# Graph layer in float32: two PSUM slots for the products instead of three, each half waited for by itself

## The edit

The products get two slots of two banks (YR = 2) instead of three, and tile t uses slot t modulo 2. Each half now has its own wait: the high half of tile t waits for the three high sums of tile t-2 (s_b), the low half for the two low sums of tile t-2 (s_a). Of the two banks that come free, one becomes a second buffer for the transposed rows of a group (hT_ps), used alternately by group. In the window stage the four accumulators are the four halves of the two slots, and the second transpose buffer is the new bank instead of mix_ps. The other buffers (z, u, sum_a, sum_b) keep their ring of three.

```diff
+YR = 2
-        y_ps = [psum(f"y_ps{r}", [P, B, F]) for r in range(RING)]
-        hT_ps = psum("hT_ps", [P, G, P])
+        y_ps = [psum(f"y_ps{r}", [P, B, F]) for r in range(YR)]
+        hT_ps = [psum(f"hT_ps{r}", [P, G, P]) for r in range(2)]
         mix_ps = psum("mix_ps", [P, 512])
-        win_ps = [y_ps[0][:, 0:G, :], y_ps[1][:, 0:G, :], y_ps[2][:, 0:G, :], y_ps[0][:, G:2 * G, :]]
-        hwT_ps = [hT_ps[:, :, :], mix_ps[:, :].rearrange("p (t e) -> p t e", t=G)]
+        win_ps = [y_ps[r][:, b0:b0 + G, :] for b0 in (0, G) for r in range(YR)]
+        hwT_ps = [hT_ps[r][:, :, :] for r in range(2)]
...
-                nc.scalar.activation(z[:, r, 2, :], y_ps[r][:, B // 2, :], ACT.Copy,
+                nc.scalar.activation(z[:, r, 2, :], y_ps[t % YR][:, B // 2, :], ACT.Copy,
...
-                nc.scalar.activation(hT[:, q, :, :], hT_ps[:, :, :], ACT.Copy).then_inc(s_hT_sb, 1)
+                nc.scalar.activation(hT[:, q, :, :], hT_ps[g % 2][:, :, :], ACT.Copy).then_inc(s_hT_sb, 1)
...
             def products(g, q, j):
-                r = (q * G + j) % RING
-                if not is_before(g, 1) or j >= RING:
-                    pe.wait_ge(s_a, g * (2 * G) + 2 * (j - RING + 1))
-                elif j == RING - 1:
-                    pe.wait_ge(s_step, 10)
-                for b0, done in ((B // 2, s_y_high), (0, s_y)):
-                    nc.tensor.matmul(y_ps[r][:, b0:b0 + B // 2, :], hT[:, q, j, :],
+                t = g * G + j
+                for b0, done, summed, sums in ((B // 2, s_y_high, s_b, 3), (0, s_y, s_a, 2)):
+                    if t >= YR:
+                        pe.wait_ge(summed, (t - YR + 1) * sums)
+                    elif t == YR - 1:
+                        pe.wait_ge(s_step, 10)
+                    nc.tensor.matmul(y_ps[t % YR][:, b0:b0 + B // 2, :], hT[:, q, j, :],
                                      w_all[:, b0:b0 + B // 2, :], start=True, stop=True).then_inc(done, 1)
...
-                    mm = nc.tensor.transpose(hT_ps[:, j, :], h[:, q, j, :], ident[:, :])
+                    mm = nc.tensor.transpose(hT_ps[g % 2][:, j, :], h[:, q, j, :], ident[:, :])
```

More of the change, by code:

```diff
@@ L483, in scale_bases @@
                 for b in range(2):
-                    ins = nc.scalar.activation(z[:, r, b, :], y_ps[r][:, b, :], ACT.Copy, scale=mix[:, q, j, b:b + 1])
+                    ins = nc.scalar.activation(z[:, r, b, :], y_ps[t % YR][:, b, :], ACT.Copy, scale=mix[:, q, j, b:b + 1])
                 ins.then_inc(s_z, 1)
@@ L594, in _ @@
             for g in range(NG):
-                mm = nc.tensor.matmul(y_ps[RING - 1][0:HI * G, 0, :],
+                mm = nc.tensor.matmul(y_ps[YR - 1][0:HI * G, 0, :],
                                       hi_hot[:, :, :].rearrange("p v (j g) -> p (v j) g", j=G)[:, :, g],
@@ L637, in _ @@
             pe.wait_ge(s_step, 9)
-            nc.tensor.matmul(y_ps[RING - 1][0:HI, G, 0:LO], same_bin[0:HI * G, :], hist4_sum[:, :],
+            nc.tensor.matmul(y_ps[YR - 1][0:HI, G, 0:LO], same_bin[0:HI * G, :], hist4_sum[:, :],
                              start=True, stop=True).then_inc(s_hist, 1)
@@ L653, in _ @@
                     pe.wait_ge(c_dst, t + 1)
-                    nc.tensor.transpose(hT_ps[:, 0, :], cdst[:, :], ident[:, :]).then_inc(c_row, 1)
+                    nc.tensor.transpose(hT_ps[0][:, 0, :], cdst[:, :], ident[:, :]).then_inc(c_row, 1)
                     pe.wait_ge(c_step, t * 7 + 1)
@@ L739, in window_counts, with add @@
                 nc.vector.tensor_reduce(bad[:, 0:1], falls[:, :], AX_X, ALU.max).then_inc(s_step, 1)
-            def add(acc, r, c, base, first):
-                return nc.vector.scalar_tensor_tensor(out=acc, in0=y_ps[r][:, base, :], scalar=c[:, base:base + 1],
+            def add(acc, t, c, base, first):
+                return nc.vector.scalar_tensor_tensor(out=acc, in0=y_ps[t % YR][:, base, :], scalar=c[:, base:base + 1],
                                                       in1=first, op0=ALU.mult, op1=ALU.add)
@@ L756, in sum_high @@
                     first = sum_b[:, r, :]
-                add(sum_b[:, r, :], r, mix[:, q, j, :], base, first).then_inc(s_b, 1)
+                add(sum_b[:, r, :], g * G + j, mix[:, q, j, :], base, first).then_inc(s_b, 1)
             def sum_low(g, q, j, base):
@@ L768, in sum_low @@
                     first = sum_a[:, r, :]
-                add(sum_a[:, r, :], r, mix[:, q, j, :], base, first).then_inc(s_a, 1)
+                add(sum_a[:, r, :], g * G + j, mix[:, q, j, :], base, first).then_inc(s_a, 1)
             def message(g, n, q, j):
@@ L857, in _ @@
             dve.wait_ge(s_hist, 1)
-            nc.vector.tensor_tensor(hist4[:, :], y_ps[RING - 1][0:HI * G, 0, :], same_tile[0:HI * G, :],
+            nc.vector.tensor_tensor(hist4[:, :], y_ps[YR - 1][0:HI * G, 0, :], same_tile[0:HI * G, :],
                                     ALU.mult).then_inc(s_step, 1)
@@ L864, in _ @@
             dve.wait_ge(s_hist, 2)
-            nc.vector.tensor_copy(hist[:, :], y_ps[RING - 1][0:HI, G, 0:LO]).then_inc(s_step, 1)
+            nc.vector.tensor_copy(hist[:, :], y_ps[YR - 1][0:HI, G, 0:LO]).then_inc(s_step, 1)
             sweep(dve, NG - 1, step, first=1)
@@ L920, in _ @@
                     dve.wait_ge(c_row, t + 1)
-                    nc.vector.tensor_scalar(ceq[:, :], hT_ps[:, 0, :], tile_dst, None, ALU.is_equal).then_inc(c_step, 1)
+                    nc.vector.tensor_scalar(ceq[:, :], hT_ps[0][:, 0, :], tile_dst, None, ALU.is_equal).then_inc(c_step, 1)
                     nc.vector.tensor_scalar(cc[:, 1:2], tile_dst, N - 0.5, None, ALU.is_gt).then_inc(c_step, 1)
```

## The computation

```python
h = jnp.maximum(_layernorm(x, axis=-1), 0.0)
# _L0_gnn_ref, with N = E = 50000, D = F = 128, R = 32, B = 8:
W_rel = jnp.einsum('rb,bdf->rdf', w_comp, weight)
seg = etype * n_nodes + dst
agg = jax.ops.segment_sum(h[src] * norm, seg, num_segments=n_rels * n_nodes)
agg = agg.reshape(n_rels, n_nodes, d_in)
node_repr = jnp.einsum('rnd,rdf->nf', agg, W_rel)
node_repr = node_repr + h_bias + h @ loop_weight
x = x + jax.nn.relu(node_repr)
```

## Where the time went without the edit

| | us |
|---|---|
| median of 3 runs | 1124.59 |
| lowest and highest run | 1123.61, 1126.68 |
| profiled execution, its own time | 1125.08 |
| profiled execution, span | 1123.3 |
| TensorE multiplications busy | 1083.2 (96%) |
| VectorE busy | 1034.3 (92%) |
| ScalarE busy | 945.1 (84%) |
| GpSimd busy | 814.4 (72%) |

### Profiler output for the unedited kernel

One profiled execution on the slowest core, in us unless ns is written; L12 is line 12 of the kernel. 1 busy time (PEld: TensorE's weight loads), 2 busy tenths in 40 slices (PEclk: granted clock), 3 DMA queues, 4 the chain that ended last, 5 costly groups with the idle time before them and its releaser, 6 DMA issues. The chain is left out here.

```text
span 1123.3 us, 24113 instructions
## 1 busy us (share of the span) xinstructions
PE 1083.2 (96%) x5096; PEld 692.8 (62%) x5096; DVE 1034.3 (92%) x4400; ACT 945.1 (84%) x3335; POOL 814.4 (72%) x1381
## 2 busy tenths in 40 slices
PE   4999999999999999999999999999499999999997
PEld 3544444444444444444444444444399999999997
DVE  5499999999999999999999999998689999999995
ACT  3499999999999999999999999997378888888885
POOL 5488888888888888888888888883355555555553
PEclk9999999999999999999999999999799999999999
DMA  2022222222222222222222222221699999999993
GB/s 77 27 63 75 72 65 73 74 71 65 74 74 63 75 72 65 73 74 72 64 74 74 63 75 72 64 74 39 182 278 295 297 298 296 300 296 299 295 300 111
DMA packets 88401, 144.56 MB, mean 129 GB/s; under 512 B 17693, under 2 KB 56926, under 8 KB 88254
## 3 DMA queue, kind: packets, MB, share of 16 engines
q0 software_dynamic: 28224, 76.93, 23.4%
q1 hardware_dynamic: 58366, 65.26, 19.1%
q10 hardware_dynamic: 1664, 0.82, 0.3%
HBM read 91.45 MB, written 51.49 MB: 127 GB/s over the span
## 5 line engine op out<-in xcount | busy, mean ns | idle before, releaser
L609 PE MATMUL y_ps<-w_all,hT 128*128 128x512 f32 x1568 | 703.4, 595 | 0.8 <-ACT hT L537 0.5
L609 PEld LDWEIGHTS y_ps<-w_all,hT 128*128 128x128 f32 x1568 | 283.8, 191 | 312.1 <-issue 287.5
L395 POOL DMA_INDIRECT xg<-x,idx x392 | 399.3, 1019 | 77.2 <-issue 50.8
L484 ACT ACTIVATE z<-y_ps,mix 128x128 f32<-128x128 f32 x784 | 244.7, 363 | 58.4 <-PE y_ps L609 49.5
L743 DVE SCALAR_TENSOR_TENSOR sum_b<-y_ps,mix,sum_b 128x128 f32<-128x128 f32 x784 | 267.7, 341 | 0.0
L369 POOL TENSOR_TENSOR u<-z 128x128 f32<-128x128 f32 x392 | 181.7, 463 | 53.9 <-ACT z L484 27.5
L433 POOL DMA_DIRECT2D out<-res x98 | 75.6, 772 | 134.7 <-DVE res L987 134.7
L743 DVE SCALAR_TENSOR_TENSOR sum_b<-y_ps,mix,z 128x128 f32<-128x128 f32 x392 | 137.1, 350 | 29.5 <-ACT z L480 7.6
L576 ACT ACTIVATE hw<-xw,shift,nrstd 128x128 f32<-128x128 f32 x392 | 161.6, 482 | 2.0 <-DVE shift L978 0.4
L667 PE MATMUL y_ps<-w_loop,hwT 128*128 128x128 f32 x782 | 152.9, 277 | 0.0
L668 PE MATMUL y_ps<-seg,pick 96*128 96x128 f32 x782 | 152.7, 277 | 0.0
(11 more groups left out here) (103 smaller groups left out, 1310.9 us busy)
## 6 DMA issues: line engine op xcount, KB each, us to landing
seg<-msgs SPq DMA_DIRECT2D x391, 96.8 KB, 3.8
msgs<-msg SPq DMA_DIRECT2D x98, 258.0 KB
xw<-x POOLq DMA_DIRECT2D x97, 256.0 KB, 5.4
out<-res POOLq DMA_DIRECT2D x97, 256.0 KB, 4.5
xg<-x,idx POOLq DMA_INDIRECT x392, 2.6
w_all<-weight ACTq DMA_DIRECT2D x1, 512.0 KB
dst_i<-dst ACTq DMA_DIRECT2D x1, 196.0 KB, 3.1
src_all<-src SPq DMA_DIRECT2D x1, 196.0 KB, 3.3
```

What stands on the lines that cost most here:

```text
L395: nc.gpsimd.indirect_dma_start(xg[:, q, j, :], None, x, bass.IndirectOffsetOnAxis(ap=idx[:, q, j:j + 1], axis=0)).then_inc(s_gather[q * G ...
L484: ins = nc.scalar.activation(z[:, r, b, :], y_ps[r][:, b, :], ACT.Copy, scale=mix[:, q, j, b:b + 1])
L609: nc.tensor.matmul(y_ps[r][:, b0:b0 + B // 2, :], hT[:, q, j, :], w_all[:, b0:b0 + B // 2, :], start=True, stop=True).then_inc(done, 1)
```

## On the chip

Slower: a run takes 8.7% more time than it did.

The changed kernel takes 1222.47 us (median; 1220.98 to 1224.71) against 1125.63 us for the kernel before beside it, a ratio of 1.087 with a 95% interval of 1.0857 to 1.0883: 97 us slower. The profiled execution has a span of 1220.0 us. The forecast was 1239 us, from 1185 to 1280.

A forecast was written before the change was run, and what follows sets the result against it. TensorE set the pace at 7.58 us a group; with two slots a loop of 2.8 + 1.69 + 2.8 + 1.47 = 8.76 us would, adding 1.18 us over some 97 groups, +114 us: 1239 us, from 1185 to 1280.

The forecast's parts named there:

- That TensorE set the pace before: Where the change acts, TensorE's multiplications show no idle time; 1266 fill 600 us, so a four-tile group takes 7.58 us.
- That the low half, not the high half, would be late: With two slots, tile 2's low half must wait for tile 0's sums, so its products can only begin at 404.11.
- That in the kernel before the low half of a tile was already through when ScalarE took it: Before the change, tile 2's low half is already through when ScalarE takes it at 404.67.
- That the delay would go round through ScalarE's program order: ScalarE works in order, never idle ahead of the high scaling, so a group's loop takes 8.76 us against 7.58.
- The mis-sized term: ScalarE's low scaling of tile 2 starts 2.8 us after the high scaling of tile 1, in place of 2.07.
- That the second transpose buffer and the new place of the window accumulators would give nothing back: The second transpose buffer removes no visible wait; the window stage keeps four accumulators and two transpose buffers, so nothing returns.
- That the releases might come in time after all, with no slowdown: VectorE moves closer to TensorE, sums come just in time, TensorE's queue sets the end at 1124 us; same 0.04.

## Looking back

### Why the prediction was right, and which term was mis-sized

The cause: with two slots the low half of a tile must wait for the low sums of the tile two before it, and this closes a loop through VectorE, TensorE and ScalarE of 8.62 us for a group of four tiles, against the 7.58 us that TensorE's own work takes; 1.04 us over some 97 groups is 101 us. The edge stage became 100.4 us longer, the window stage behind it 3.7 us shorter, and the kernel went from 1125.63 to 1222.47 us. With the three slots and banks of before, where only the low half's wait was moved one tile closer, it took 1222.7 us, a ratio of 1.0875 (1.0857 to 1.0893) to the kernel before; the change itself has 1.087 (1.0857 to 1.0883). That one wait is enough for all of the loss.

Point by point:

- That TensorE set the pace before: right. Its multiplications had no idle time, and when each half was waited for by itself with three slots, the time stayed (1123.4 against 1122.45 us). With TensorE full, the looser wait gained nothing here.
- That the low half, not the high half, would be late: right. In 600 us of the changed kernel the weight loads waited 205 us for the low sums and 0.5 us for the high sums.
- That in the kernel before the low half of a tile was already through when ScalarE took it: not quite. In the stretch that was read, ScalarE waited 0.20 us for TensorE ahead of that scaling (at 404.67), so the half came only just then. The sum doesn't use this.
- That the delay would go round through ScalarE's program order: right in sort. The parts of the loop were forecast as 2.8 + 1.69 + 2.8 + 1.47 us and measured as 2.73 + 1.69 + 2.73 + 1.47. With one of ScalarE's means moved out of one step of the loop, and the same work in sum, 13 us came back (1210.77 us against 1223.82 us for a kernel with the changed kernel's waits measured beside it), half of the 27 us that the loop alone gives, as another wait, by the rows the one for TensorE, came next.
- The mis-sized term: 2.8 us from a high scaling to the next tile's low scaling, measured as 2.73. Of it 1.51 us, up to the end of the low sums, came true. The rest was put together from a weight load (0.19), two multiplications (0.9) and a tail (0.15) in series; these make 1.24 us, but 1.25 to 1.3 was written and 1.29 went into the sum. The trace shows 1.22 (409.64 to 410.86): 0.06 until the load starts, 1.12 for the load and both multiplications, which are shown starting with it, and 0.04 until ScalarE starts. So TensorE's part was put 0.12 us too high and the two hand-overs, 0.10 us together, were left out; that these nearly cancel was luck, and the larger part of the 0.07 us is the rounding up. Twice 0.07 us a group over 97 groups is 14 of the 17 us by which the forecast of 1239 us was too high; the rest is the shorter window stage.
- That the second transpose buffer and the new place of the window accumulators would give nothing back: close, and an effect of theirs is not shown. With the waits of two slots and the old buffers the kernel took 1223.82 us, a ratio of 1.0898 (1.0871 to 1.0924), which overlaps that of the change. From the first normalised rows to the end of the span, the four profiled kernels with the new layout take 320.2 to 321.3 us and the four with the old one 321.4 to 324.3. So the layout may have given back some 2 us; one profile of each is too little to say.
- That the releases might come in time after all, with no slowdown, the rival that the prediction named: it didn't come true. VectorE did not move closer to TensorE, because the low sums come 1.51 us after ScalarE's high scaling of the next tile both before (402.60 to 404.11) and after (408.13 to 409.64). VectorE's slack rose, from 3% of the stretch to 14%, and didn't help: the sums wait for data, not for their turn.

The Trainium skill says on the page Perfetto Trace Analysis (Optimization Strategy) that one and the same gap, again and again on the engine that should be full, can mean that there isn't room in SBUF or PSUM for the next tile. The trace agrees in the gap: the weight loads of TensorE waited about 1 us for sum_a in the same place of group after group (1.01 us at 409.70; 205 us in 600), and with the waits of three slots this is gone. What counted were the waits and not the room: with three slots in place and only the waits of two, the loads waited the same 205.1 us.

### What to carry to other kernels

Before a buffer is taken from a ring, write down the loop that it closes: who frees the slot, behind which other instructions of that engine, and what must happen on each engine in program order until the next slot is freed. Take the steps of the loop from the timeline and compare their sum with the busy time of the engine that sets the pace; if the loop is longer, the buffer was carrying the difference, even if no wait for it showed. A release by halves shortens the loop (with two slots waited for as a whole the kernel took 1483.18 us, by halves 1222.47). Here it freed the high half, whose wait was 0.5 us in 600, and not the low half, which still waited 205.

### What the runs showed of the hardware

VectorE's message sum (line 777, both inputs in SBUF) took 294 ns on average before, 310 ns in the changed kernel and 452 ns where both low sums were moved ahead of the first high sum. The timeline of that run shows a long one together with GpSimd's sum:

```profile
411.06 0.46 POOL L370 TENSOR_TENSOR u<-z 128x128 f32<-128x128 f32 x1 [0.54 <-ACT z L485]
411.12 0.54 DVE L777 TENSOR_TENSOR msg<-sum_a,sum_b 128x128 f32<-128x128 f32 x1
```

Elsewhere in that run, where they don't overlap, the message sum takes about 0.28 us. Between 100 and 700 us of that run, 149 of the 286 message sums took over 0.32 us, and 145 of these end 0.14 to 0.16 us after a GpSimd sum that they overlap, however early they began (here 411.66 after 411.52). Four message sums a group, each 0.14 us longer than in the changed kernel (452 against 310 ns), are 0.57 us of the 8.42 us that a group took there. That the overlap is the cause was not tried by itself, but the common end behind GpSimd's sum speaks for it. The Trainium skill has on the page SBUF — State Buffer (Who interferes with whom) that a VectorE instruction with two SBUF inputs contends with a GpSimd instruction that reads SBUF; the rows above agree with it.
